# A gated attention and mixture-of-experts block on one core: the opening laid out anew, statistics moved between steps and engines, the second norm one step and y's addition three steps later

## The chip, the core and the metric

The kernel runs on one core of one Trainium2 chip. Five engines work side by side, each through its own list of instructions in order, and wait for each other through semaphores: TensorE (PE in the profile; PEld is its weight load), VectorE (DVE), ScalarE (ACT), GpSimd (POOL) and SyncE (SP), which only issues transfers. Times are device microseconds (us) of the core, from the profiler or from runs without it; lower is better.

## The reference, cut to what matters

```python
def _layernorm(x, axis=-1, eps=1e-05):
    m = jnp.mean(x, axis=axis, keepdims=True)
    v = jnp.var(x, axis=axis, keepdims=True)
    return (x - m) / jnp.sqrt(v + eps)

# x (32, 128, 128); weight = ctx (32, 128, 128); layer_idx (128,)
w = weight[layer_idx]
x = x + tanh(g_xattn[0]) * einsum('bsd,sod->bso', _layernorm(x), w)

xt = _layernorm(x).reshape(n, d)
shared = relu(xt @ sW1 + sb1) @ sW2 + sb2
probs = softmax(xt @ router_W + router_b)          # 15 experts
top_p, top_i = top_k(probs, 3)
cw = zeros((n, 15)).at[arange(n)[:, None], top_i].set(top_p)
h = relu(einsum('nd,edh->neh', xt, eW1) + eb1)
ye = einsum('neh,ehd->ned', h, eW2) + eb2
x = x + tanh(g_ffn[0]) * (shared + einsum('ned,ne->nd', ye, cw))
```

So each of 128 positions has its own 128 x 128 matrix, picked by an index out of 32, and each of 4096 tokens goes through a shared expert and 15 experts with a gate each (zero for all but three).

## The kernel before

The 128 positions are cut into 8 chunks (c = 0 to 7) of 16 positions by 32 batches, 512 tokens each. A chunk goes through 16 **steps** u, one per expert (u = 0 is the shared one). Products keep float32 precision by splitting each operand into a rounded part (hi) and the rest (lo), three matmuls per product.

In a step `first(c, u)` makes z = W1 x for expert u (three matmuls, into one of four PSUM banks), `scale(c, u)` on VectorE applies relu, bias and the expert's gate (t), ScalarE rounds it (`hi_t`), GpSimd or, in four steps a chunk, VectorE takes the difference (`low`, t_lo), and five steps later (`LAG`) `second` adds the expert's output to `y_bank`. `first` waits until `scale` has left the bank of four steps ago.

Beside that runs the work for other chunks, at the steps that the tables `AB_1` to `B_USUAL` name (one entry per piece, the number is the step), and `plan(c)` says which tables hold in chunk c. For chunk c + 3: statistics of x (`stats1`, `means1`, `rsqrt1` on GpSimd, `shift1`) and the gather of its matrices. For chunk c + 2: first norm, its transposes (`transpose1`, `copy1`), the product with the picked matrices (`cross`, 16 small matmuls into `att_bank`, 32 records in the trace), the addition (`add`), statistics and `norm2`. For chunk c + 1: transposes of the second norm (`transpose2`, `hi`, `lo`), router logits, exponentials, top three, gates, their transposes and copies (`transpose3`, `copy3`). `copy_y` takes y of chunk c - 1 out of its bank, `y_transpose(c)` and `y_add(c)` give the steps at which TensorE turns it back and VectorE adds it into `out_sb`.

An engine does all this in program order. SyncE's queue is one more such list. In its loop (lines 314 to 326) each chunk c has, in this order: the first 8 gathers of chunk c + 3 (each copies one 64 KB matrix from `ctxT`, waiting before the first for `att_done`), `store(c - 1)` (waits for `out_ready`, which y's addition sets), `write_gates(c + 1)` to DRAM, four of the five `spread_gates(c + 1, ...)` back to all partitions, the other 8 gathers of chunk c + 3 and the last spread. A gather needs registers loaded with indices, too.

Before the loop lies the opening, written out by hand: load of the 32 matrices, 8 times four transposes of them (`transpose_ctx`) and copies into `ctxT` by ScalarE and VectorE, statistics and norm of chunks 0 and 1, picks of the matrices of chunk 0 (VectorE and ScalarE) and chunk 1 (ScalarE), then norm, router and gates of chunk 0, with four gates spread by TensorE (`spread_directly`), the others through DRAM. `keep_awake` issues transposes that nobody reads. `w1_raw`, the first expert weights, shares the memory of `gates_all`.

```python
            for c in range(NCHUNK):
                if c + 3 < NCHUNK:
                    gather(c + 3, range(0, POS // 2))
                if c > 0:
                    store(c - 1)
                if c + 1 < NCHUNK:
                    write_gates(c + 1)
                    spread_gates(c + 1, range(0, len(GROUP) - 1))
```

## Time and profile before

| | us |
|---|---|
| median of 3 runs (264.43 to 266.1) | 265.49 |
| the profiled execution's own time | 262.7 |
| its span, first to last instruction | 260.9 |
| TensorE busy | 236.8 (91%) |
| VectorE busy | 187.3 (72%) |
| GpSimd busy | 156.3 (60%) |
| ScalarE busy | 139.9 (54%) |

The page cuts the span into 40 slices of 6.5 us and prints per engine the busy share in tenths (9 is 90% or more), and for TensorE the granted clock (PEclk, tenths of full speed; it has two levels, 1.2 and 2.4 GHz). Matmuls overlap in the records, so durations of single ones add up to more than the busy time. In a timeline row "[1.38 <-issue]" is idle time of that engine before the row and what ended it; "issue" means that the profile shows nothing it waited for, which is where a transfer's landing can stand. SPq rows are SyncE's issues of transfers: their duration is that of issuing.

### The profile page before, as it was taken

The numbers are of one execution on the slowest core, as the hardware profiler recorded it, in microseconds if no ns is written. First come the engines' busy times: TensorE is split into PE (matmuls) and PEld (weight loads), VectorE is DVE, ScalarE is ACT, GpSimd is POOL, SyncE is SP. The second block draws the span as 40 slices with busy tenths as digits, with TensorE's granted clock in tenths as the row PEclk, the third lists the DMA queues.
The fourth block names the chain that finished last, engine by engine and source line by source line (L and its number), as shares of the span: only waits on it lengthen the run. The fifth ranks groups of instructions, "written<-read, shape, count | busy, mean of one in ns | idle before, by whom it ended". The sixth has DMA issues, their size and how long they took to land.

```text
span 260.9 us, 4773 instructions
## 1 busy us (share of the span) xinstructions
PE 236.8 (91%) x1339; PEld 191.2 (73%) x1339; DVE 187.3 (72%) x552; ACT 139.9 (54%) x277; POOL 156.3 (60%) x153
## 2 busy tenths in 40 slices
PE   7479867599788999799999999999999999999992
PEld 7467635478566888688888888888888878887881
DVE  1666768884886897399759975997599688744661
ACT  1057677432556369328842885288526754554431
POOL 2305158752882578438953795379635965698730
PEclk9977988989999999999999999999999999999998
DMA  7991139531695039905980598049703921790101
GB/s 253 286 267 56 53 119 360 142 101 31 214 375 182 5 90 368 331 22 154 383 273 3 145 378 287 2 140 335 258 3 115 425 108 34 215 401 4 44 0 40
DMA packets 28236, 45.69 MB, mean 175 GB/s; under 512 B 4121, under 2 KB 20794, under 8 KB 26162
## 3 DMA queue, kind: packets, MB, share of 16 engines
q1 hardware_dynamic: 27824, 44.99, 52.2%
q10 hardware_dynamic: 386, 0.39, 0.5%
q8 instruction: 11, 0.18, 0.3%
q14 instruction: 15, 0.12, 0.2%
HBM read 36.73 MB, written 2.34 MB: 150 GB/s over the span
## 4 chain that ended last, share of the span: by engine, by line
PE 63%; issue 10%; POOL 10%; DVE 9%; ACT 4%; DMA 2%; ACTq 1%; DVEq 0%; POOLq 0%
POOL t_lo L398 9%; PE z L555 8%; PE y_bank L584 8%; PE y_bank L582 8%; PE y_bank L583 8%; PE z L557 8%; PE z L556 8%; DVE t_all L1114 2%; PE att_bank L477 2%; DMA x_sb<-in_x 2%; DVE bn L930 1%; PE flip_bank L448 1%; PE z L645 1%; PE z L434 1%; PE small_bank L631 1%
## 5 line engine op out<-in xcount | busy, mean ns | idle before, releaser
L398 POOL TENSOR_TENSOR t_lo<-t_all,t_hi 128x512 fp32r<-128x512 f32 x98 | 127.2, 1310 | 67.9 <-ACT t_hi L826 66.0
L1114 DVE SCALAR_TENSOR_TENSOR t_all<-z,neg_b1T,gates_all 128x512 f32<-128x512 f32 x120 | 88.0, 742 | 38.3 <-PE z L557 34.6
L826 ACT ACTIVATE t_hi<-t_all 128x512 fp32r<-128x512 f32 x128 | 79.1, 627 | 67.4 <-DVE t_all L1114 65.6
L555 PE MATMUL z<-x_hi,w_hi 128*128 128x512 f32 x126 | 53.5, 424 | 2.4 <-DVE t_all L1114 2.4
L582 PE MATMUL y_bank<-t_hi,w_hi 128*128 128x512 f32 x128 | 51.4, 401 | 0.4 <-POOL t_lo L398 0.4
L584 PE MATMUL y_bank<-t_lo,w_hi 128*128 128x512 f32 x128 | 51.2, 400 | 0.0
L583 PE MATMUL y_bank<-t_hi,w_lo 128*128 128x512 f32 x128 | 50.9, 397 | 0.0
L557 PE MATMUL z<-x_hi,w_lo 128*128 128x512 f32 x126 | 50.0, 397 | 0.0
L556 PE MATMUL z<-x_lo,w_hi 128*128 128x512 f32 x126 | 49.6, 394 | 0.0
L555 PEld LDWEIGHTS z<-x_hi,w_hi 128*128 128x128 f32 x126 | 24.1, 191 | 8.3 <-POOL w_lo L384 2.4
L582 PEld LDWEIGHTS y_bank<-t_hi,w_hi 128*128 128x128 f32 x128 | 24.3, 190 | 6.0 <-issue 0.8
L584 PEld LDWEIGHTS y_bank<-t_lo,w_hi 128*128 128x128 f32 x128 | 24.3, 190 | 5.7
L583 PEld LDWEIGHTS y_bank<-t_hi,w_lo 128*128 128x128 f32 x128 | 24.4, 190 | 5.4
L557 PEld LDWEIGHTS z<-x_hi,w_lo 128*128 128x128 f32 x126 | 23.9, 190 | 5.5
L556 PEld LDWEIGHTS z<-x_lo,w_hi 128*128 128x128 f32 x126 | 24.1, 191 | 4.0
L1123 DVE TENSOR_TENSOR t_lo<-t_all,t_hi 128x512 fp32r<-128x512 f32 x30 | 23.2, 775 | 3.9 <-ACT t_hi L826 3.9
L734 ACT ACTIVATE xn<-x_sb,shift,rstd 128x128 f32<-128x128 f32 x28 | 12.2, 483 | 3.0 <-DVE shift L1020 2.7
L722 ACT ACTIVATE xn<-x_sb,shift,rstd 128x128 f32<-128x128 f32 x24 | 10.4, 483 | 3.4 <-DVE shift L942 3.4
L930 DVE BATCH_NORM_STATS2 bn<-x_sb 128x6 f32<-128x128 f32 x32 | 6.9, 278 | 5.6 <-DMA x_sb<-in_x 5.6
L362 POOL TENSOR_TENSOR rstd<-var_eps,minus_half 128x4 f32<-128x4 f32 x8 | 9.3, 1163 | 0.7
L517 PE MATMUL small_bank<-router_parts,x_hi 128*128 128x32 f32 x32 | 6.9, 244 | 2.6 <-issue 2.6
L477 PE MATMUL att_bank<-ctx_of_pos,xnT 128*32 128x128 f32 x224 | 7.6, 275 | 1.4 <-issue 1.4
(142 smaller groups left out, 266.4 us busy)
## 6 DMA issues: line engine op xcount, KB each, us to landing
gates_all<-gates_scratch SPq DMA_DIRECT2D x16, 1024.0 KB, 7.5
gates_all<-gates_scratch SPq DMA_DIRECT2D x14, 512.0 KB, 4.8
ctx_of_pos<-ctxT SPq DMA_DIRECT2D x96, 64.0 KB, 4.4
gates_all<-gates_scratch SPq DMA_DIRECT2D x8, 768.0 KB, 8.7
gates_all<-in_ctx SPq DMA_DIRECT2D x4, 512.0 KB, 5.4
x_sb<-in_x SPq DMA_DIRECT2D x28, 64.0 KB, 2.9
out_dram<-out_sb SPq DMA_DIRECT2D x28, 64.0 KB, 1.7
gates_all<-in_L_ffn_eW SPq DMA_DIRECT2D x1, 512.0 KB, 6.5
```

What stands on the lines that cost most here:

```text
L398: pool.tensor_tensor(t_lo[n][:, :], t[n], t_hi[n][:, :].bitcast(F32), ALU.subtract).then_inc(t_lo_made_pool, 1)
L477: mm = nc.tensor.matmul(att_bank[32 * q:32 * q + 32, i * D:(i + 1) * D], xnT[:, i, 32 * q:32 * q + 32], ctx_of_pos[c % 2][:, TILES * q + i ...
L555: nc.tensor.matmul(zu, w1_hi[:, u, :], x2_hi[p][:, :], start=True, stop=False)
L556: nc.tensor.matmul(zu, w1_hi[:, u, :], x2_lo[p][:, :], start=False, stop=False)
L557: nc.tensor.matmul(zu, w1_lo[:, u, :], x2_hi[p][:, :], start=False, stop=True).then_inc(z_done, 1)
L582: nc.tensor.matmul(y_bank[:, :], w2_hi[:, u, :], t_hi[n][:, :], start=c == 0 and u == 0, stop=False)
L583: nc.tensor.matmul(y_bank[:, :], w2_lo[:, u, :], t_hi[n][:, :], start=False, stop=False)
L584: mm = nc.tensor.matmul(y_bank[:, :], w2_hi[:, u, :], t_lo[n][:, :], start=False, stop=ends)
L734: last = nc.scalar.activation(xn2[:, i, :], x_sb[:, c * TILES + i, :], ACT.Identity, bias=shift2[:, i:i + 1], scale=rstd2[:, i:i + 1])
L826: nc.scalar.activation(t_hi[n][:, :], t[n], ACT.Copy).then_inc(t_hi_made, 1)
L1114: nc.vector.scalar_tensor_tensor(t[n], z[u % Z_BANKS][:, :], neg_b1T[:, u:u + 1], gates_all[:, u - 1, :], ALU.max, ALU.mult).then_inc(t_re ...
L1123: nc.vector.tensor_tensor(t_lo[n][:, :], t[n], t_hi[n][:, :].bitcast(F32), ALU.subtract).then_inc(t_lo_made_dve, 1)
```

## The change

1. **Steps.** y's transposes move to step 8, y's addition from step 7 to step 10 (in chunk 1 it stays at 9). `norm2` of the usual chunk moves from 10 to 11, `stats2` from 7 to 8, the statistics `stats1` and `means1` of chunk c + 3 from steps 9 and 10 to 1 and 2. In chunks 0 and 1 most pieces of the tables move by one to four steps.
2. **Shifts.** `shift1` and `shift2` (minus mean times root) are made by GpSimd in two small operations, no longer by VectorE in one.
3. **Router.** Top three are found on the logits, beside the exponentials, and the exponentials of the chosen are kept by a comparison; the separate maximum is gone.
4. **Opening.** x of chunk 0 is loaded ahead of the matrices, half of it by SyncE. Norm, transposes and product of chunk 1 come later; its 16 matrices are gathered by SyncE instead of picked by ScalarE. VectorE picks 12 of chunk 0's, ScalarE 4. tanh stands behind the picks. The first four experts' matmuls start together; two banks serve the direct spreads. `w1_raw` lies in the last 16 tiles of `x_sb`, so x of chunks 4 to 7 is loaded after the low parts are made, and the first spreads through DRAM don't wait for them. In chunk 0 step 1's t_lo goes to GpSimd.
5. **Offsets.** The biases of the second product are summed by TensorE in PSUM.

```diff
-    A_USUAL = dict(norm1=0, transpose1=3, copy1=3, cross=4, add=5, stats2=7, rsqrt2=9, shift2=10, norm2=10)
-    B_USUAL = dict(transpose2=0, hi=0, lo=1, router=3, logits=4, exps=4, choose=5, transpose3=9, copy3=8)
+    LATE = dict(stats1=1, means1=2, rsqrt1=2)
+    A_USUAL = dict(norm1=0, transpose1=3, copy1=3, cross=4, add=5, stats2=8, rsqrt2=10, norm2=11)
+    B_USUAL = dict(transpose2=0, hi=0, lo=1, router=3, logits=4, exps=4, top3=5, sums=6, gates=7, transpose3=9,
+                   copy3=8)
...
     def y_transpose(c):
-        return 8 if c == 1 else 6
+        return 8
 
     def y_add(c):
-        return 9 if c == 1 else 7
+        return 10 if c > 1 else 9
...
-        w1_raw = early[:, NMAT * P:NMAT * P + NE * H].rearrange("p (e h) -> p e h", e=NE)
+
+        w1_raw = x_sb[:, NTILE - NE:NTILE, :]
+        X_EARLY = (NTILE - NE) // TILES
...
+            load_x(sp, 0, (0, 1))
             for n in range(CTX_LOADS):
...
-                if n == CTX_LOADS - 2:
-                    load_x(sp, 1)
-            sp.dma_start(scales_in[:, 0:1], g_xattn.partition_broadcast(P)).then_inc(scales_loaded, 16)
-            sp.dma_start(scales_in[:, 1:2], g_ffn.partition_broadcast(P)).then_inc(scales_loaded, 16)
+            load_x(sp, 1)
...
+            sp.wait_ge(idx_ready, 1)
+            gather(1)
             load_x(sp, 2)
+            write_gates(0)
+
+            sp.wait_ge(ctx_transposed, CTX_BANKS)
+            spread_gates(0, range(DIRECT, len(GROUP)))
             load_x(sp, 3)
-            sp.wait_ge(idx_ready, 1)
-            sp.wait_ge(ctx_copied_act, CTX_BANKS // 2)
-            sp.wait_ge(ctx_copied_dve, CTX_BANKS // 2)
-            gather(2, range(0, 10))
-            write_gates(0)
-
-            sp.wait_ge(ctx_transposed, CTX_BANKS)
-            spread_gates(0, range(DIRECT, DIRECT + 1))
+            gather(2)
             sp.wait_ge(w1_lo_dve, len(W1_LO_DVE))
             sp.wait_ge(w1_lo_pool, len(W1_LO_POOL))
-            spread_gates(0, range(DIRECT + 1, len(GROUP)))
-            gather(2, range(10, POS))
-            for c in range(4, NCHUNK):
+            for c in range(X_EARLY, NCHUNK):
                 load_x(sp, c)
...
+                pool.tensor_scalar(neg_mean2[:, :], mean_var2[:, :, 0], -1.0, None, ALU.mult).then_inc(ln2_neg_mean, 1)
+                pool.wait_ge(ln2_rstd, c)
+                pool.wait_ge(ln2_neg_mean, c)
+                pool.tensor_tensor(shift2[:, :], neg_mean2[:, :], rstd2[:, :], ALU.mult).then_inc(ln2_shift, 1)
...
-            def first_two():
+            def first_four():
 
                 pe.wait_ge(first_hi, 2)
                 pe.wait_ge(w1_hi_made, 1)
-                for u in range(2):
+                pe.wait_ge(biases_copied, 2)
+                for u in range(Z_BANKS):
                     nc.tensor.matmul(z[u][:, :], w1_hi[:, u, :], x2_hi[0][:, :], start=True, stop=False)
...
-                if m == 3:
-                    transpose_xn(0)
-                if m == 5:
-                    transpose_xn(1)
+            transpose_xn(0)
+            keep_awake(6, y_bank)
             cross_first(0)
             cross_first(1)
-            keep_awake(14, z[3])
+            keep_awake(20, z[3])
             transpose_first(0)
...
-            for n in range(6, POS):
-                last = pick(1, n)
-            last.then_inc(picked_second, 1)
+            norm1(1, 0)
+            norm1(1, 1)
```

How the lists of two engines change. First VectorE in a usual chunk, from the end of the gates of the next chunk (`L1087`, `L1083` after the change) to y's addition, the row that writes `out_sb` (`t_all` rows are scales, one per step; `bn2` and `mean_var2` statistics for the second norm; `t_lo` is low). Before:

```order
L1087 TENSOR_TENSOR gates_tok<-gates_tok 128x4x15
L1008 BN_STATS bn<-x_sb 128x6 x2
L1095 SCALAR_TENSOR_TENSOR out_sb<-small_bank,scales,x_sb 128x512
L1114 SCALAR_TENSOR_TENSOR t_all<-z,neg_b1T,gates_all 128x512
L1008 BN_STATS bn<-x_sb 128x6 x2
```

After:

```order
L1083 TENSOR_TENSOR gates_tok<-gates_tok 128x4x15
L1110 SCALAR_TENSOR_TENSOR t_all<-z,neg_b1T,gates_all 128x512
L1009 BN_STATS bn<-x_sb 128x6 x2
L1110 SCALAR_TENSOR_TENSOR t_all<-z,neg_b1T,gates_all 128x512
L1009 BN_STATS bn<-x_sb 128x6 x2
L1016 BN_AGGR mean_var<-bn 128x2 x4
L1110 SCALAR_TENSOR_TENSOR t_all<-z,neg_b1T,gates_all 128x512
L1119 TENSOR_TENSOR t_lo<-t_all,t_hi 128x512
L1091 SCALAR_TENSOR_TENSOR out_sb<-small_bank,scales,x_sb 128x512
```

Three scales (steps 8, 9 and 10), the whole of the second norm's statistics and one low now stand between the gates and y's addition; before, half a statistics group did.

Second SyncE ahead of its loop, around the write of chunk 0's gates (`gates_scratch`), with the last gather before it (`ISA` sets an address register) and what follows. Before:

```order
L254 ISA
L254 DMA ctx_of_pos<-ctxT 128x128
L261 DMA gates_scratch<-gatesT 15x512
L271 DMA gates_all<-gates_scratch 128x2048
L271 DMA gates_all<-gates_scratch 128x1536
L271 DMA gates_all<-gates_scratch 128x2048
L250 TENSOR_LOAD idx
```

After:

```order
L261 ISA
L261 DMA ctx_of_pos<-ctxT 128x128
L244 DMA x_sb<-in_x 32x512 x4
L268 DMA gates_scratch<-gatesT 15x512
L278 DMA gates_all<-gates_scratch 128x2048
L278 DMA gates_all<-gates_scratch 128x1536
L278 DMA gates_all<-gates_scratch 128x2048
L244 DMA x_sb<-in_x 32x512 x4
L254 TENSOR_LOAD idx
```

Ahead of the write stood 10 gathers, which belong to chunk 2, and all 8 pieces of x for chunks 2 and 3; now it is 16 gathers, which belong to chunk 1, and the 4 pieces of x for chunk 2. Behind it follow x of chunk 3, all 16 gathers of chunk 2 (6 of them before), then as before x of chunks 4 to 7 and the loop.

## Rows read from the trace of the kernel before

**Rows 1.** The page, granted clock of TensorE in 40 slices:
```profile
PEclk9977988989999999999999999999999999999998
```
**Rows 2.** Busy time by windows: window, length, busy per engine, clock, DMA share, GB/s:
```profile
90.00:100.00 10.00, 10.00 (x49) 8.02 (x48) 8.52 (x27) 6.87 (x13) 7.20 (x8) 1.00 0.48 135
100.00:110.00 10.00, 8.62 (x72) 6.98 (x71) 5.31 (x11) 6.18 (x13) 6.69 (x6) 1.00 1.04 369
```
**Rows 3.** Timeline of the opening: start, duration, engine, line, operation, count, idleness before:
```profile
8.73 0.88 DVE L930 BATCH_NORM_STATS2 bn<-x_sb 128x6 f32<-128x128 f32 x4 [5.60 <-DMA x_sb<-in_x]
...
11.11 0.66 DVE L959 COPY ctxT<-z 128x512 f32<-128x512 f32 x1
...
11.68 1.10 DVE L950 TENSOR_SCALAR xn<-x_sb,mean_var,rstd 128x128 f32<-128x128 f32 x4
...
12.62 1.09 ACT L834 ACTIVATE ctxT<-z 128x512 f32<-128x512 f32 x2 [1.53 <-issue]
...
18.36 1.18 DVE L1189 COPY ctx_of_pos<-ctxT 128x128 f32 x8 [0.22 <-DVE ctxT L959]
...
25.41 0.74 PE L564 MATMUL z<-x_hi,w_hi 128*128 128x512 f32 x2 [0.47 <-ACT x_hi L751]
...
31.01 0.22 DVE L1087 TENSOR_TENSOR gates_tok<-gates_tok 128x60 fp32r<-128x60 f32 x1
```
**Rows 4.** Timeline of chunk 0, TensorE at the router of chunk 1:
```profile
49.10 0.25 PE L517 MATMUL small_bank<-router_parts,x_hi 128*128 128x32 f32 x1 [2.63 <-issue]
```
**Rows 5.** Timeline of SyncE's queue, opening and chunk 0:
```profile
13.00 4.82 SPq L240 DMA_DIRECT2D x_sb<-in_x  x8
22.05 6.38 SPq L254 DMA_DIRECT2D ctx_of_pos<-ctxT  x10
34.46 0.38 SPq L261 DMA_DIRECT2D gates_scratch<-gatesT  x1
36.08 2.82 SPq L271 DMA_DIRECT2D gates_all<-gates_scratch  x3
...
44.46 9.18 SPq L240 DMA_DIRECT2D x_sb<-in_x  x16
```
**Rows 6.** Chain of waits, product of chunk 3: start, duration, what:
```profile
84.53 1.01 PE att_bank L477 x32
```
**Rows 7.** Timeline of SyncE's queue, chunks 0 and 1:
```profile
64.86 0.38 SPq L261 DMA_DIRECT2D gates_scratch<-gatesT  x1
...
90.40 3.43 SPq L279 DMA_DIRECT2D out_dram<-out_sb  x4
...
95.52 1.77 SPq L271 DMA_DIRECT2D gates_all<-gates_scratch  x4
98.19 5.08 SPq L254 DMA_DIRECT2D ctx_of_pos<-ctxT  x8
```
**Rows 8.** Timeline of TensorE in chunk 2, product of chunk 4:
```profile
107.89 1.08 PE L477 MATMUL att_bank<-ctx_of_pos,xnT 128*32 128x128 f32 x32 [1.38 <-issue]
```
**Rows 9.** Timeline of SyncE's queue, chunk 2:
```profile
116.79 1.75 SPq L279 DMA_DIRECT2D out_dram<-out_sb  x4
...
120.25 1.99 SPq L271 DMA_DIRECT2D gates_all<-gates_scratch  x4
```
**Rows 10.** Timeline, TensorE and VectorE at step 10 of chunk 2, and chunk 5's product:
```profile
116.98 0.47 PE L555 MATMUL z<-x_hi,w_hi 128*128 128x512 f32 x1
...
119.56 0.73 DVE L1114 SCALAR_TENSOR_TENSOR t_all<-z,neg_b1T,gates_all 128x512 f32<-128x512 f32 x1
...
134.12 1.08 PE L477 MATMUL att_bank<-ctx_of_pos,xnT 128*32 128x128 f32 x32
```
**Rows 11.** Busy time by windows, within chunk 0 (columns as in rows 2):
```profile
52.00:54.00 2.00, 2.00 (x6) 1.52 (x6) 1.89 (x7) 0.82 (x2) 0.69 (x1) 0.50 0.52 114
```
**Rows 12.** VectorE's shift of the second norm: count, shortest/median/longest ns, first and last start:
```profile
L1020 DVE SCALAR_TENSOR_TENSOR shift<-mean_var,rstd x7: 154/164/1248, 41.9 to 199.5; 128x4 f32<-128x4 f32 x7
```
**Rows 13.** The gathers' line, from issue to landing:
```profile
DMA to landing us min/median/max: 1.8/4.4/7.4
```

More of the change, by code:

```diff
@@ L409, in _ @@
             pool.wait_ge(gates_done, 1)
-            pool.wait_ge(w2_lo_dve, 1)
             for n in range(len(W2_LO_POOL)):
                 lo_w2(n)
-            for n in range(4, len(W1_LO_POOL)):
-                lo_w1(n)
             for c in range(NCHUNK):
                 for u in range(NE):
+                    if c == 0 and u in (4, 5):
+                        lo_w1(u)
                     for f, at_step in plan(c):
@@ L438, in transpose_xn @@
             def transpose_xn(c):
-                bank = SECOND_FLIP if c == 1 else flip_bank
-                if c < 2:
-                    pe.wait_ge(xn_early, c + 1)
+                if c == 0:
+                    pe.wait_ge(xn_early, 1)
+                elif c == 1:
+                    pe.wait_ge(first_lo, 1)
+                    pe.wait_ge(ln1_done, 2)
                 else:
@@ L629, in offsets @@
                     pe.wait_ge(logits_summed, 4)
+                    nc.tensor.matmul(small_bank[:, OFF_COL:OFF_COL + NE], b2rows[:, :], ident[0:NE, 0:NE],
+                                     start=True, stop=False)
                 for e in es:
                     mm = nc.tensor.matmul(small_bank[:, OFF_COL + e:OFF_COL + e + 1], w2_raw[:, e + 1, :],
-                                          biasT[:, 0, e:e + 1], start=True, stop=True)
+                                          b1T[:, e:e + 1], start=False, stop=e == E - 1)
                 if es[-1] == E - 1:
@@ L680, in _ @@
                         offsets(range(5 * (u - 11), 5 * (u - 10)))
-                    if c == 0 and u in (5, 6):
-                        spread_directly(u - 3)
+                    if c == 0 and u == 5:
+                        second(0, 0)
+                        spread_directly(2)
+                    if c == 0 and u == 6:
+                        spread_directly(3)
                     if c > 0 and u == LAG:
@@ L703, in _ @@
                         transpose_y(c - 1)
-                    if c == 0 and u == NE - 1:
+                    if c == 1 and u == 0:
                         transpose_offsets()
@@ L743, in copy_xnT @@
                     act.wait_ge(att_done, c - 1)
-                bank = SECOND_FLIP if c == 1 else flip_bank
-                nc.scalar.activation(xnT[:, :, :].rearrange("p i t -> p (i t)"), bank[:, :], ACT.Copy)\
+                nc.scalar.activation(xnT[:, :, :].rearrange("p i t -> p (i t)"), flip_bank[:, :], ACT.Copy)\
                   .then_inc(xnT_copied, 1)
@@ L895, in _ @@
                         copy_spread(u + 1)
-                    if c == 0 and u == 1:
+                    if c == 0 and u == 2:
                         hi_w2(8, 16)
@@ L1042, in shift_logits, with top_three, sum_exps @@
                 dve.wait_ge(logits_summed, 2 * c + 1)
[L1043 removed]
+                nc.vector.tensor_tensor(logits[:, :, 0:E], logits[:, :, 0:E], parts[:, :, 1, 0:E], ALU.add)\
                   .then_inc(logits_summed, 1)
                 dve.wait_ge(logits_summed, 2 * c + 2)
[L1046 to L1051 removed]
+                for i in range(TILES):
+                    last = nc.vector.max(top8[:, i, :], logits[:, i, 0:E])
+                last.then_inc(top8_done, 1)
+                dve.wait_ge(top8_done, c + 1)
+                if c > 0:
+                    dve.wait_ge(exps_done, c)
+                nc.vector.tensor_tensor(shifted[:, :, :], logits[:, :, 0:E], top8[:, :, 0:1].to_broadcast([P, TILES, E]),
+                                        ALU.subtract).then_inc(logits_shifted, 1)
+            def top_three(c):
+                nc.vector.memset(top8[:, :, TOPK:8], NO_LOGIT).then_inc(top3_kept, 1)
+                dve.wait_ge(top3_kept, c + 1)
+                for i in range(TILES):
+                    last = nc.vector.match_replace(struck[:, i, :], top8[:, i, :], logits[:, i, :], CHOSEN)
+                last.then_inc(top3_struck, 1)
+            def sum_exps(c):
                 dve.wait_ge(exps_done, c + 1)
@@ L1186, in _ @@
             for i in range(TILES):
-                for q in (0, 1):
+                for q in range(3):
                     n = TILES * q + i
@@ L1249, in _ @@
                             shift_logits(f)
-                        for n, part in enumerate((probabilities, top_three, gates)):
-                            if at.get("choose") == u - n:
-                                part(f)
+                        if at.get("top3") == u:
+                            top_three(f)
+                        if at.get("sums") == u:
+                            sum_exps(f)
+                        if at.get("gates") == u:
+                            gates(f)
                     if c > 0 and u == y_add(c):
```

280 lines of the change are left out of this document (124 added, 156 removed).

## The prediction

> **What bounds the kernel now.** I read the page first, then the busy time by windows, the chain of work that ended last and the timeline of each stall in it. The granted clock shows digits of 7 and 8 only in the first nine of 40 slices and in the last, so before 59 us [rows 1]. In windows of 10 us it is busy 10.00 of 10.00 from 80 to 250 us, with one exception: 100 to 110, at 8.62 [rows 2]. So chunks 2 to 7 are bound by TensorE's own work, and a product (`cross`, one chunk's 16 small attention matmuls) follows the product before at about 26 us (107.89 to 134.12 [rows 8, 10]). What an edit can give back lies before 80 us, and in that one hole. What it can take lies anywhere, once something is later than TensorE.
>
> The hole has a cause that can be read. The product of chunk 4 starts at 107.89 after 1.38 us of idleness, "issue" as releaser [rows 8]. Of its four conditions three (xnT copied, x1 of chunk 3, gates of chunk 2) were met before; the fourth is the landing of 16 gathered matrices. SyncE's queue, which works strictly in order, shows why they are late: store of chunk 0 at 90.40, spreads at 95.52, second half of the gather at 98.19 for 5.08 us [rows 7]. That half waits behind the store, and the store waits for y's addition. First spread to last landing: 107.89 - 95.52 = 12.3 us.
>
> **Part 1: y's addition from step 7 to step 10 (chunks 2 to 7).** Nothing is added to VectorE; the instruction goes behind scale 10 and low 9. But SyncE's loop is unchanged, so the store, the next chunk's gates, four spreads and eight gathers all queue behind it. Before, in chunk 2: store 116.79, spreads 120.25, so 3.46 for store, gates and their way through memory [rows 9], product of chunk 5 at 134.12 with no idleness [rows 10]. The gap from spreads to product is 13.87, so slack is 13.87 - 12.3 = 1.6.
> After: z of step 10 starts at 116.98 and takes some 0.95. Earliest: 117.93 + scale 0.75 + low 0.7 + addition 0.75 and two hops = 120.2. Latest: VectorE is where it was, scale 10 at 119.56 [rows 10], so 121.8. I take 121.1, as the two statistics groups and the shifts leave this stretch, but the gates' small operations stay. The store moves by 121.1 - 116.8 = 4.3. Chain: 121.1 + 3.46 + 12.3 = 136.9, against 134.1. TensorE stalls 2.8 us. This happens where a gather is behind the store: chunks 2, 3 and 4, hurting the products of chunks 5, 6 and 7. Chunk 1 keeps its step 9. Three stalls of 2.8: **+8.4**. Bounds: the half gather's issue ends 7.75 after the first spread [rows 7] and a matrix lands 1.8 to 7.4 after its issue [rows 13]; with 120.2 and 1.8 the data is there at 133.2, no stall; with 121.8 and no slack it is 5.0. So 0 to 15 in all.
> A rule speaks for the low end. The Trainium skill ("DMA: Bandwidth & Descriptors", section on the anatomy of one DMA) fits a transfer with 2.0 us plus bytes at 436 GB/s, for GpSimd's queue; spreads and half gather, 3.4 MB, would be an estimate of 9.8 us instead of the 12.3 that the trace shows. By it the stall would be 0.2 and this term under 1.
>
> **The clock after a stall.** TensorE idles 2.63 us before 49.10 [rows 4]; at 52 to 54 the granted clock is 0.50 [rows 11], 1.2 instead of 2.4 GHz. That window alone loses 0.5 x 2 = 1.0, and the stretch is a little longer than it; I take 1.5, at most 1.7. After the idleness of 1.38 none shows (1.38 lies in a window of clock 1.00 [rows 2, 8]). 2.8 is nearest to 2.63. After the first two stalls the queue sets the pace and hides most of it; after the last it counts in full. **+1.5**, bounds 0 and 3 x 1.7 = 5.
>
> **Part 2: the opening.** ScalarE's first copy of a transposed bank waited for tanh and 24 index registers until 12.62; VectorE's picks of matrices began at 18.36, the first expert matmul at 25.41, gates were complete at 31.23 [rows 3]. In the new order tanh stands behind the picks and ScalarE needs 4 indices; x of chunk 0 is asked for first, so statistics start at about 7.5 instead of 8.73. Statistics 0.9 + 0.4, four copies at 0.7 and the norm of 1.1 [rows 3] on VectorE, with short waits for the rows' roots, end at about 12.9. Then 12 picks at 1.18 / 8 = 0.15 instead of 8 (+0.6): 4.8 us earlier in all. From the picks on the chain is the old one, with statistics of chunk 1 (0.9 + 0.4) and the router's split before the first matmul, which now also waits for the biases: about 21.7, and gates at 27.4 instead of 31.2 (the exponentials are no longer between logits and top three). The transposed gates are then copied at 29.7, where SyncE wrote them at 34.46 [rows 5]. Without other limits chunk 0 gains more: spreads no longer wait for the weights' low parts, the router of chunk 1 (49.10 [rows 4]) needs no full stop. I get its first router matmul at 47.0, now two steps later in the program, and the end of chunk 0 some 7 us earlier.
>
> **Part 3: what the opening costs SyncE.** The 16 picks of chunk 1 that ScalarE made become 16 gathers in the queue. Rates: gather 6.38 / 10 = 0.64, x 9.18 / 16 = 0.57 [rows 5]. The queue after its loads (13.0): registers 1.6, gather 10.2, x 2.3 = 27.1; waits for gates to 29.7; write and memory 1.6, three spreads 2.8, x 2.3, registers and gather 11.8, x of four chunks 9.2, registers 0.8 and half gather 5.1 [rows 7]: 63.3. Only then can gates of chunk 1 be written; before, that was at 64.86 [rows 7]. TensorE could have them at about 60. So of 7 us won, VectorE's step 1 of chunk 1 sees 3.5, and the product of chunk 3 needs 63.3 + 1.6 + 12.3 = 77.2 against 84.53 [rows 6], where TensorE by itself would be at 84.53 - 7 = 77.5 or a little sooner. Gain there 7.0 by TensorE, 7.3 by the queue, if VectorE catches up. In chunk 1 the gates now precede y's addition in step 9 (+1.1), against which the store took 3.43 [rows 7], as long as store, write and the way through memory together in chunk 2 [rows 9]. At the product of chunk 4 I take **-6.6**. Bounds: the queue without its wait for gates gives -9; if VectorE does not catch up, -3.
>
> **Part 4: statistics, shifts, norms.** The shift goes to GpSimd: two small operations more, about 0.5 us for each of two per chunk, none on VectorE. VectorE's shift takes 0.16 as a rule and up to 1.25 [rows 12], and this spread leaves VectorE. Second norm one step later, chunk statistics earlier: their consumer is in the next chunk. All of it hides under TensorE's saturated steps: 0; if GpSimd were late, its t_lo would stall TensorE, at most 0.5 a chunk.
>
> **Sum.** -6.6 + 8.4 + 1.5 = +3.3. The profiled execution took 262.7 (span 260.9 and 1.8 around it), so 266.0; it is 2.8 below the median of the runs, 265.49, so there 265.5 + 3.3 = 268.8. All below is on that median.
>
> **Rivals.**
> A. *The gathers are not late: faster.* The landing of chunk 1's gather, 12.3, comes after a queue that had been slow; if later ones land 10 to 10.5 after the spreads, a stall is 0.5 to 1. Price: -6.6 + 3 x 0.75 = -4.3: 261.2. Point of decision: 10.9 us from spread to landing (the three stalls then sum to 4, net -2.6). For it: issue ends at 7.75 and the least landing is 1.8. Against: the only visible case [rows 7, 8].
> The rule of the Trainium skill named in Part 1 ("DMA: Bandwidth & Descriptors") would bring this rival's result.
> B. *Gains and losses cancel.* Stalls of 1.5 to 2, no clock loss: -6.6 + 5.3 = -1.3 or, with clock, near 0: 265.
> C. *The opening gives little.* VectorE, started late in chunk 1, holds TensorE, or the opening idles enough to run at half clock: -3 + 8.4 + 1.5 = +7: 272.5. For it: the clock's digits of 7 and 8 all lie in the opening and chunk 0 [rows 1]. Against: warming matmuls were raised from 16 to 34.
>
> **How the numbers follow.** Forecast 0.50, A 0.15, B 0.20, C 0.15. Range: from A's point to beyond C, 261.5 to 273.5. About 1% (2.65 us) is what can be told from no change. Faster by more is A: 0.15. Within 1%: B and a tenth from the forecast's low side: 0.30. Slower: the rest, 0.55.
>
> **What would show it.** First expert matmul near 21.7; SyncE's write of chunk 1's gates near 63; idleness before the products of chunks 5, 6, 7 of about 2.8 each, with gathers issued 4 us later against the product than before, and half clock behind some. If those three holes are absent, Part 1 is wrong and the time falls to 261. If the write of chunk 1's gates follows the transposes directly, Part 3 is wrong. If chunks 2 to 7 show other holes, on GpSimd's t_lo, Part 4 is.

## The result and the profile after

| | before | after |
|---|---|---|
| median of the runs beside each other (4 and 4) | 264.96 | 275.76 |
| lowest and highest of them | 262.97, 266.1 | 273.92, 277.99 |
| ratio, 95% interval | | 1.042 (1.036 to 1.049): slower |
| the profiled execution's own time, and its span | 262.7, 260.9 | 277.99, 276.2 |
| granted clock of the span | 0.971 | 0.948 |

The change costs 10.8 us by the medians; 3.3 were forecast. Executions of one kernel lie some 4 us apart, and with the same instructions up to there the product of chunk 3 starts at 83.47 here and at 79.66 in e1_add_back below, so places before 100 us are compared between executions with care. The profiled execution of after is the longest of its four, that of before (262.7) is shorter than its four: these two are 15.3 us apart.

The page of after, busy time, and the slices of TensorE and its clock, against [rows 1]:

```profile
PE 247.2 (90%) x1358; PEld 196.2 (71%) x1358; DVE 184.3 (67%) x528; ACT 137.8 (50%) x261; POOL 163.0 (59%) x182
...
PE   7698949999789979999499996999699999999993
...
PEclk9999986869979999999979997999989999999998
```

TensorE's 4, 6 and 6 in slices 20, 25 and 29 are new, and in the same slice or the next the clock stands at 7 or 8 (the 7 in slice 28 has no hole just ahead of it). Timeline of after, TensorE, the products of chunks 3 to 7 (the last one in part), against [rows 6, 8, 10]:

```profile
83.47 1.08 PE L491 MATMUL att_bank<-ctx_of_pos,xnT 128*32 128x128 f32 x32
...
107.43 1.08 PE L491 MATMUL att_bank<-ctx_of_pos,xnT 128*32 128x128 f32 x32
...
137.99 1.93 PE L491 MATMUL att_bank<-ctx_of_pos,xnT 128*32 128x128 f32 x32 [3.91 <-issue]
...
168.87 1.93 PE L491 MATMUL att_bank<-ctx_of_pos,xnT 128*32 128x128 f32 x32 [2.69 <-issue]
...
199.74 0.65 PE L491 MATMUL att_bank<-ctx_of_pos,xnT 128*32 128x128 f32 x8 [2.67 <-issue]
```

Three holes, before exactly the three products that the prediction named. They sum to 9.3 us, but the spacing of products tells more: 30.6, 30.9 and 30.9 us where it was 26.2. That is 13.7 us in all. The rest of the 15.3 is 2.1 from the last product to the end (76.5 us, before 74.3), less 0.5 at the product of chunk 4. And a product takes 1.93 instead of 1.08 us: TensorE resumes at 1.2 GHz (granted clock 0.60 from 168 to 172).

Timeline of after, SyncE's queue, the opening and chunks 0, 2 and 3, against [rows 5, 7, 9]:

```profile
15.61 11.00 SPq L261 DMA_DIRECT2D ctx_of_pos<-ctxT  x16
...
28.79 0.37 SPq L268 DMA_DIRECT2D gates_scratch<-gatesT  x1
...
54.49 5.00 SPq L261 DMA_DIRECT2D ctx_of_pos<-ctxT  x8
64.56 0.37 SPq L268 DMA_DIRECT2D gates_scratch<-gatesT  x1
...
120.83 1.75 SPq L286 DMA_DIRECT2D out_dram<-out_sb  x4
122.62 0.89 SPq L268 DMA_DIRECT2D gates_scratch<-gatesT  x1
124.67 1.78 SPq L278 DMA_DIRECT2D gates_all<-gates_scratch  x4
127.33 5.09 SPq L261 DMA_DIRECT2D ctx_of_pos<-ctxT  x8
...
152.93 1.75 SPq L286 DMA_DIRECT2D out_dram<-out_sb  x4
```

The store of chunk 1 follows the product at 107.43 by 13.4 us (before: 116.79 - 107.89 = 8.9), the spreads follow the store by 3.8, the next product follows the spreads by 13.3. Then the store of chunk 2 follows the product at 137.99 by 14.9. In the opening the queue's last gather is issued by 59.49, and SyncE then waits 5 us for the gates of chunk 1.

Timeline of after, TensorE in the opening and at the start of chunk 2, then GpSimd at 38 us, against [rows 3]:

```profile
21.13 1.18 PE L578 MATMUL z<-x_hi,w_hi 128*128 128x512 f32 x4 [0.22 <-ACT x_hi L770]
...
39.73 0.79 PE L568 MATMUL z<-x_hi,w_hi 128*128 128x512 f32 x1 [3.91 <-POOL w_lo L398]
...
99.99 0.63 PE L509 MATMUL flip_bank<-ident,xn 128*128 128x128 f32 x4 [1.81 <-ACT xn L754]
```
```profile
38.50 1.18 POOL L398 TENSOR_TENSOR w_lo<-x_sb,w_hi 128x256 fp32r<-128x256 f32 x1
```

The first expert matmul comes 4.3 us earlier than before (25.41). Then TensorE needs the low part of weights 8 and 9, which GpSimd now makes behind two t_lo, root and shift and a third t_lo: 3.91 us of idleness that before had no counterpart at this place. The 1.81 us before 99.99 come up again under e9_root_at_11.

### The profile page after: what moved, and what is told of

Same layout as the page of the kernel before. It is cut to its first block, busy times and chain, and to the rows that moved or that the text cites. A ratio compares the mean times of both kernels' runs of the same rounds, so it can differ in the third digit from the quotient of the medians.

```text
span 276.2 us, 4828 instructions
## 1 busy us (share of the span) xinstructions
PE 247.2 (90%) x1358; PEld 196.2 (71%) x1358; DVE 184.3 (67%) x528; ACT 137.8 (50%) x261; POOL 163.0 (59%) x182
## 4 chain that ended last, share of the span: by engine, by line
PE 59%; issue 11%; DVE 8%; DMA 8%; POOL 8%; ACT 4%; SPq 1%; DVEq 0%; POOLq 0%; ACTq 0%
PE z L568 8%; PE y_bank L597 8%; PE y_bank L599 8%; PE y_bank L598 8%; PE z L569 8%; PE z L570 8%; POOL t_lo L412 5%; DMA gates_all<-in_ctx 3%; PE att_bank L491 3%; DMA gates_all<-gates_scratch 3%; DVE t_all L1110 2%; DMA gates_scratch<-gatesT 1%; PE small_bank L651 1%; PE att_bank L544 1%; PE flip_bank L509 1%
## 5 line engine op out<-in xcount | busy, mean ns | idle before, releaser
L568 PE MATMUL z<-x_hi,w_hi 128*128 128x512 f32 x124 | 54.5, 440 | 3.9 <-POOL w_lo L398 3.9
L598 PE MATMUL y_bank<-t_hi,w_lo 128*128 128x512 f32 x128 | 51.5, 402 | 0.0
L569 PE MATMUL z<-x_lo,w_hi 128*128 128x512 f32 x124 | 50.4, 407 | 0.0
L568 PEld LDWEIGHTS z<-x_hi,w_hi 128*128 128x128 f32 x124 | 24.3, 196 | 10.8 <-POOL w_lo L398 4.3
L1119 DVE TENSOR_TENSOR t_lo<-t_all,t_hi 128x512 fp32r<-128x512 f32 x29 | 21.5, 742 | 4.1 <-ACT t_hi L845 4.1
L491 PE MATMUL att_bank<-ctx_of_pos,xnT 128*32 128x128 f32 x224 | 11.0, 358 | 9.3 <-issue 9.3
L491 PEld LDWEIGHTS att_bank<-ctx_of_pos,xnT 128*32 128x32 f32 x224 | 8.4, 142 | 12.2 <-issue 11.7
L742 ACT ACTIVATE xn<-x_sb,shift,rstd 128x128 f32<-128x128 f32 x28 | 12.1, 482 | 1.6 <-POOL shift L371 1.6
L754 ACT ACTIVATE xn<-x_sb,shift,rstd 128x128 f32<-128x128 f32 x28 | 12.1, 480 | 1.3 <-POOL shift L393 1.3
L361 POOL TENSOR_SCALAR var_eps<-mean_var 128x4 f32<-128x4 f32 x8 | 1.8, 227 | 12.6 <-DVE mean_var L948 12.3
L1080 DVE CAST gates_tok<-gates_tok 128x60 fp32r<-128x60 f32 x16 | 8.9, 597 | 0.3
```

What stands on the lines that cost most here:

```text
L491: mm = nc.tensor.matmul(att_bank[32 * q:32 * q + 32, i * D:(i + 1) * D], xnT[:, i, 32 * q:32 * q + 32], ctx_of_pos[c % 2][:, TILES * q + i ...
L568: nc.tensor.matmul(zu, w1_hi[:, u, :], x2_hi[p][:, :], start=True, stop=False)
L569: nc.tensor.matmul(zu, w1_hi[:, u, :], x2_lo[p][:, :], start=False, stop=False)
L598: nc.tensor.matmul(y_bank[:, :], w2_lo[:, u, :], t_hi[n][:, :], start=False, stop=False)
L742: last = nc.scalar.activation(xn[:, i, :], x_sb[:, m, :], ACT.Identity, bias=shift1[:, m:m + 1], scale=rstd1[:, m:m + 1])
L1119: nc.vector.tensor_tensor(t_lo[n][:, :], t[n], t_hi[n][:, :].bitcast(F32), ALU.subtract).then_inc(t_lo_made_dve, 1)
```

## The experiments

Medians in us, the kernel before beside them (its median 264.0 to 265.3). Runs of one kernel lie 2.8 to 6.7 us apart, so differences of one or two us between medians say little by themselves.

| run | what | us | ratio to before (95%) |
|---|---|---|---|
| after | the change | 275.76 | 1.042 (1.036 to 1.049) |
| e1_add_back | y's addition back | 261.14 | 0.989 (0.981 to 0.997) |
| e2_store_last | store behind the spreads | 262.15 | |
| e3_only_add_late | before, addition late | 282.25 | 1.067 (1.059 to 1.075) |
| e4_lo_ahead | GpSimd in chunk 0 | 274.9 | |
| e5_hole_filled | holes filled | 273.16 | 1.023 (1.012 to 1.035) |
| e6_add_at_9 | addition one step earlier | 265.2 | 1.005 (1.000 to 1.010) |
| e7_opening_pool | e1, GpSimd in chunk 0 | 263.39 | 0.994 (0.989 to 0.999) |
| e8_gates_step6 | e1, gates at 6 | 260.85 | 0.984 (0.979 to 0.988) |
| e9_root_at_11 | e8, root at 11 | 261.65 | 0.987 (0.978 to 0.995) |
| e10_opening_again | e9, opening | 259.43 | 0.981 (0.973 to 0.988) |
| e11_opening_filled | e9, opening filled | 260.29 | 0.989 (0.982 to 0.996) |
| e12_best | e11, store last | 259.13 | 0.976 (0.970 to 0.982) |

### Which part costs the time

**e1_add_back**

```diff
     def y_transpose(c):
-        return 8
+        return 8 if c == 1 else 6
...
-        return 10 if c > 1 else 9
+        return 9 if c == 1 else 7
```

> The changed kernel with y's transposes and addition back at steps 6 and 7 (8 and 9 in chunk 1); all else as changed. Theory Q (the queue): the store of chunk c-1 waits for y's addition and holds the gates, the spreads and the half gather behind it. Then the idleness of 3.91, 2.69 and 2.67 us before the products of chunks 5, 6 and 7 vanishes, these products follow each other at 26.2 instead of 30.9 us, and the time falls from 275.8 to 261 to 265. Rival N (the other edits of the usual chunk: second norm a step later, statistics moved, shifts on GpSimd): stalls stay, at least 270.

Measured 261.14. Its timeline, TensorE, products of chunks 4 to 7:

```profile
103.62 1.08 PE L491 MATMUL att_bank<-ctx_of_pos,xnT 128*32 128x128 f32 x32
...
130.20 1.08 PE L491 MATMUL att_bank<-ctx_of_pos,xnT 128*32 128x128 f32 x32
...
156.83 1.08 PE L491 MATMUL att_bank<-ctx_of_pos,xnT 128*32 128x128 f32 x32
...
183.47 1.08 PE L491 MATMUL att_bank<-ctx_of_pos,xnT 128*32 128x128 f32 x32
```

No hole is left. Rival N falls: the other edits together are a gain, 4.2 us by the medians (interval of the ratio 0.981 to 0.997). The spacing, 26.6, is not quite the old 26.2, though.

**e2_store_last**

```diff
-                if c > 0:
-                    store(c - 1)
                 if c + 1 < NCHUNK:
                     write_gates(c + 1)
...
                     spread_gates(c + 1, range(len(GROUP) - 1, len(GROUP)))
+                if c > 0:
+                    store(c - 1)
```

> The changed kernel with y's addition left at step 10, but SyncE's store moved from ahead of the gates to behind the last spread of its chunk. Theory Q: it is the store's place in the queue that matters, so the stalls vanish with the addition where it is: gates of the next chunk are written about 1.8 us after their transposes, products at 26.2 us from each other, 261 to 265. Rival V (the addition itself, at a crowded place of VectorE, or the landing of gathers beside other transfers, holds TensorE): no change, 274 to 277.

Measured 262.15 (259.97 to 264.27). SyncE's queue in its timeline, chunk 2, then VectorE's y addition there:

```profile
113.92 0.37 SPq L268 DMA_DIRECT2D gates_scratch<-gatesT  x1
115.47 1.98 SPq L278 DMA_DIRECT2D gates_all<-gates_scratch  x4
118.34 5.17 SPq L261 DMA_DIRECT2D ctx_of_pos<-ctxT  x8
...
124.19 1.90 SPq L286 DMA_DIRECT2D out_dram<-out_sb  x4
```
```profile
115.70 0.74 DVE L1091 SCALAR_TENSOR_TENSOR out_sb<-small_bank,scales,x_sb 128x512 f32<-128x512 f32 x1
```

The products of chunks 4 to 7 start at 103.06, 129.65, 156.38 and 183.13, with no idleness before them. y's addition follows the first by 12.6 us, as in the changed kernel (107.43 to 120.06), and costs nothing that the runs can tell from e1. This settles it: not the addition, but SyncE's wait for it, ahead of gates, spreads and gathers, is the loss. Rival V falls.

**e3_only_add_late** makes the same edit to the kernel before (transposes at 8, addition at 10 for c > 1).

> The kernel before with y's transposes at step 8 and its addition at step 10 in chunks 2 to 7, nothing else. Theory Q: the whole loss comes from this edit, three stalls of 3 to 4 us and half clock behind each: 13 to 16 us more than before, 278 to 281. The prediction's size for it was 9.9: 275. Rival N (the loss needs the other edits too): under 268.

Measured 282.25 (277.52 to 284.03), 16.9 us more than before and a little over the 278 to 281 expected. The profiled execution is the shortest of the four; its span is 14.8 us above that of before. Its timeline, TensorE:

```profile
108.48 1.08 PE L477 MATMUL att_bank<-ctx_of_pos,xnT 128*32 128x128 f32 x32
...
137.79 1.08 PE L477 MATMUL att_bank<-ctx_of_pos,xnT 128*32 128x128 f32 x32 [3.03 <-issue]
...
168.25 1.08 PE L477 MATMUL att_bank<-ctx_of_pos,xnT 128*32 128x128 f32 x32 [2.62 <-issue]
...
199.78 0.49 PE L477 MATMUL att_bank<-ctx_of_pos,xnT 128*32 128x128 f32 x9 [3.49 <-issue]
```

The edit alone is enough. The first period is 29.3: 3.1 above 26.2, close to the 2.8 forecast. The next are 30.5 and 31.5 (in the last, the spreads came 1.3 us later behind the store than in the others). So the first stall was sized rightly here, and what follows it wasn't. Why the median lies 2 us above the 14.8 of the profiled execution, no trace shows.

### What a stall costs beyond its idleness

**e5_hole_filled**: in `cross`, the wait for the gathers moved behind the others, and ahead of it

```diff
+                if c > 4:
+                    keep_awake(22, att_bank)
+                pe.wait_ge(ctx_gathered[c % 2], 16 * POS * ((c + 1) // 2))
```

> The changed kernel, y's addition still at step 10, with 22 transposes that nobody reads ahead of the wait for the gathers of chunks 5, 6 and 7: TensorE works about 2.6 us of the stall instead of idling. Theory C (clock in the loop): the granted clock stays at 1.00 behind the product, which takes 1.08 instead of 1.93 us; the store then follows the product after 13.4 instead of 14.9 us, so the next products follow at 29.3 instead of 30.9 us. Gain 0 at the first stall, 1.5 at each of the next two and 1.3 behind the last: about 4 us, 271 to 272.5. Rival (the prediction: the queue's pace hides the clock but for the last): gain at most 1.5, 274 to 275.

Measured 273.16, 2.6 below the change; the intervals (1.012 to 1.035, 1.036 to 1.049) just don't touch, but the single runs overlap (271.14 to 277.02 against 273.92 to 277.99). The windows around the product of chunk 5 (137.99 in after, 139.40 here), first of after, then of this kernel:

```profile
136.00:140.00 4.00, 2.01 (x33) 1.66 (x33) 0.00 (x0) 0.21 (x1) 2.29 (x2) 0.76 0.88 319
140.00:144.00 4.00, 4.00 (x15) 3.23 (x16) 2.43 (x12) 0.63 (x1) 0.00 (x0) 0.82 0.11 32
```
```profile
136.00:140.00 4.00, 3.13 (x46) 2.89 (x50) 1.42 (x6) 1.11 (x3) 3.87 (x4) 1.00 1.05 378
140.00:144.00 4.00, 4.00 (x35) 3.15 (x24) 2.55 (x12) 0.63 (x1) 0.00 (x0) 1.00 0.30 91
```

The clock stays at 1.00 behind all three products (from 136 to 144, 168 to 176 and 196 to 204; in after it was 0.60 from 168 to 172 and 0.64 from 200 to 204), and the store follows its product after 13.4 us three times (139.40 to the row below, 169.79 to 183.19, 199.17 to 212.59), as at the undisturbed product of chunk 4, instead of 14.9. SyncE's queue in its timeline:

```profile
152.80 1.76 SPq L286 DMA_DIRECT2D out_dram<-out_sb  x4
154.61 0.46 SPq L268 DMA_DIRECT2D gates_scratch<-gatesT  x1
157.74 1.77 SPq L278 DMA_DIRECT2D gates_all<-gates_scratch  x4
```

That is theory C's mechanism. Its size, 4 us, was not quite reached: in this execution (276.45 us, among its longest) the periods are 30.5, 30.4 and 29.4, as the write of the gates took 3.1 us on its way where 1.65 is usual, and the first spread-to-product gap was 13.3. What makes this execution long lies earlier: from the product of chunk 4 (108.89) to the end it takes 165.5 us, after 168.8. So the gain is 3.3 by these two traces and 2.6 by the medians, between the rival's 1.5 and the 4.

**e6_add_at_9**: `y_add` returns 9 for every chunk.

> The changed kernel with y's addition at step 9 instead of 10 in chunks 2 to 7 as well. Theory L (a loop: product, addition, store, gates, spreads, half gather, product): store one step of 1.4 to 1.5 us earlier, 11.9 us behind the product; 11.9 + 3.4 + 12.4 = 27.7 us from product to product against the 26.6 that TensorE needs, so stalls of 1.1 to 1.5 us. If these are too short to cost clock, the time is 261.1 + 3 x 1.1 = 264.5 to 266; if they cost it as the long ones do, 268 to 270.

Measured 265.2. Its timeline, TensorE:

```profile
104.82 1.08 PE L491 MATMUL att_bank<-ctx_of_pos,xnT 128*32 128x128 f32 x32
...
132.42 1.08 PE L491 MATMUL att_bank<-ctx_of_pos,xnT 128*32 128x128 f32 x32 [0.95 <-issue]
...
160.64 1.08 PE L491 MATMUL att_bank<-ctx_of_pos,xnT 128*32 128x128 f32 x32 [1.54 <-issue]
```

Periods of 27.6, 28.2 and 27.9 (27.7 expected), holes of 0.95 to 1.54 and the product at its full rate behind them. From step 7 to 9 the cost is 4 us, from 9 to 10 another 10.6. The edge lies where the loop outgrows TensorE's period. Beyond it each us of delay counts three times, and the longer stalls also take the clock, 1.3 to 1.5 us each: together these account for most of the 10.6, not for all of it.

### What is left in the opening and in the router

**e4_lo_ahead** on the changed kernel (shown, with `rsqrt2=5` in `AB_1`), **e7_opening_pool** on e1 (both `lo_w1` ahead of GpSimd's loop, `dve_lo(0)` again [0, 1, 5], `rsqrt2=4`):

```diff
-                    if c == 0 and u in (4, 5):
-                        lo_w1(u)
+                    if c == 0 and u in (3, 5):
+                        lo_w1(4 if u == 3 else 5)
```

> The changed kernel with GpSimd's order in chunk 0 altered: the low part of the first expert weights 8 and 9 at step 3 instead of 4, and the second norm's root and shift of chunk 1 at step 5 instead of 3. Theory G: the opening's gain is lost where TensorE waits 3.91 us for that low part (39.73) and then runs at half clock for 5 us; both go, the product of chunk 3 comes at 79 to 81 instead of 83.5 and the time falls by 3 to 5 us, to 271 to 273. Rival W (chunk 0 and 1 are held by the spread gates, VectorE or the queue): another wait takes its place, the product of chunk 3 stays at 83 and the time at 275 to 276.

> The kernel of e1_add_back with GpSimd's work in chunk 0 ordered otherwise: both low parts of the weights 8 to 11 directly behind those of the second weights, step 1's t_lo on VectorE again, the root of chunk 1's second norm at step 4. Theory G: the wait of 3.91 us at 39.82 for that low part falls to under 1 and the half clock behind it goes, 2 to 4 us less: 257 to 259. Rival: the next wait (t_lo at step 3 or 4, or the second norm of chunk 1) takes its place, as it did with 5.17 us in e4_lo_ahead: 260 to 262.

Neither gained clearly: 274.9 (272.66, 272.67, 277.13 and 278.38) against 275.76, and 263.39 against 261.14 of e1, above what both theory and rival expected. One row from TensorE's timeline of e4, then one of e7:

```profile
44.25 1.09 PE L509 MATMUL flip_bank<-ident,xn 128*128 128x128 f32 x4 [5.17 <-ACT xn L754]
```
```profile
44.71 1.09 PE L509 MATMUL flip_bank<-ident,xn 128*128 128x128 f32 x4 [3.27 <-ACT xn L754]
```

The wait for the low part is gone and others have taken its place. They are not the same. In e4 the norm waits for GpSimd's shift, which this very edit made later (its root starts at 39.41, in after at 35.15). In e7 the shift is ready by 39.15, and ScalarE's norm starts only at 42.41, behind a t_hi that had waited 1.86 us for VectorE's scale. So GpSimd is not the only engine without slack here.

**e8_gates_step6**: in e1 the transposes of the gates wait in every chunk. TensorE's weight load in e1:

```profile
139.13 0.41 PEld L544 LDWEIGHTS att_bank<-ident,gates_tok 128*112 128x112 f32 x4 [0.45 <-DVE gates_tok L1083]
```

```diff
-    B_USUAL = dict(..., top3=5, sums=6, gates=7, ...
+    B_USUAL = dict(..., top3=5, sums=6, gates=6, ...
```

> The kernel of e1_add_back with gates at step 6 instead of 7 of the usual chunk. In e1_add_back TensorE's transposes of the gates (step 9) wait for VectorE's last part of them, and products follow at 26.6 us against 26.22 before. Theory S (the router's new steps): that wait of about 0.24 us per chunk goes, six chunks, 1.4 us less: 259 to 260, products at 26.35. Rival (the pace comes from elsewhere, such as the statistics or GpSimd's shifts): still 26.6, 261.

Measured 260.85. Products of chunks 4 and 5 in its timeline:

```profile
104.47 1.08 PE L491 MATMUL att_bank<-ctx_of_pos,xnT 128*32 128x128 f32 x32
...
130.82 1.08 PE L491 MATMUL att_bank<-ctx_of_pos,xnT 128*32 128x128 f32 x32
```

The spacing is 26.35, exactly as expected of theory S. The difference in time (260.85 against 261.14, where 259 to 260 was expected) is too small for the runs to tell; the spacing is the evidence.

**e9_root_at_11**: `rsqrt2=11` instead of 12 in `A_3`. In e8, ScalarE's and TensorE's timeline show the wait:

```profile
94.71 0.88 ACT L754 ACTIVATE xn<-x_sb,shift,rstd 128x128 f32<-128x128 f32 x2 [1.33 <-POOL shift L393]
```
```profile
97.02 0.63 PE L509 MATMUL flip_bank<-ident,xn 128*128 128x128 f32 x4 [1.82 <-ACT xn L754]
```

> The kernel of e8_gates_step6 with the second norm's root and shift of chunk 3 (in chunk 1) on GpSimd at step 11 instead of 12. There ScalarE waits 1.33 us for GpSimd's shift and TensorE 1.82 us (97.02) for the norm behind it, at the first step of chunk 2. Theory P (shifts on GpSimd, priced at nothing by the prediction, cost this): the root comes one t_lo of 1.3 us earlier, the hole falls to 0.5 or less and the time by 1.3 to 1.8: 259 to 259.6. Rival (the norm is late by VectorE's statistics or ScalarE's own order): hole and time unchanged, 260.9.

The hole fell from 1.82 to 0.38 (99.98, same row), so theory P holds for the place. The time did not fall (261.65, 258.79 to 263.8). In the profiled execution a hole of 0.69 opened before the product of chunk 4, whose gathers are behind the store of chunk 0, and TensorE spent a long stretch at half clock. Inconclusive for the time. One of its windows:

```profile
62.00:66.00 4.00, 4.00 (x11) 3.01 (x11) 1.14 (x3) 0.00 (x0) 0.72 (x1) 0.50 0.02 4
```

**e10_opening_again** (first diff, with `norm2=6` in `AB_1`) and **e11_opening_filled** (second), both on e9:

```diff
+            lo_w1(4)
             for c in range(NCHUNK):
...
-                    if c == 0 and u in (4, 5):
-                        lo_w1(u)
+                    if c == 0 and u == 5:
+                        lo_w1(5)
```
```diff
+                if c == 0 and u == 8:
+                    keep_awake(28, z[0])
+                if c == 0 and u in (4, 6, 8):
+                    pe.wait_ge(w1_lo_pool, u // 2 + 1)
...
```

> The kernel of e9_root_at_11 with the low part of weights 8 and 9 ahead of GpSimd's first t_lo, that of 10 and 11 at step 5, and chunk 1's second norm at step 6 instead of 7. Theory G: the wait of 3.91 us at 39.7 shrinks to about 1.6 (now for t_lo of step 3), no long wait behind it, less half clock: the product of chunk 2 at 52 to 53.5 instead of 54.4 to 55.2, time 1.5 to 3 us below e9_root_at_11. Rival (as in e4_lo_ahead and e7_opening_pool another wait of 3 us or more appears, then VectorE is what holds chunk 0): no gain.

> The kernel of e9_root_at_11 with 28 transposes that nobody reads (3.3 us) into the free bank ahead of the wait of 3.91 us for the low part of weights 8 and 9. Theory C (clock): nothing comes earlier at 39.7, but the half clock of 5 to 6 us behind it goes, 2 to 2.6 us less: product of chunk 2 at 52 to 53; time 2 us below e9_root_at_11. Rival (half clock there has another cause, or the following waits take the gain): 0 to 0.5.

259.43 and 260.29, 2.2 and 1.4 below e9, with intervals that overlap. Of e10 one row from TensorE's timeline, two from SyncE's and one from VectorE's, the scale of step 1 of chunk 1, which is the first to need one of that chunk's gates; then the same scale in e1; then two rows of e11, TensorE:

```profile
38.79 0.47 PE L598 MATMUL y_bank<-t_hi,w_hi 128*128 128x512 f32 x1 [2.15 <-POOL t_lo L412]
```
```profile
55.43 5.00 SPq L261 DMA_DIRECT2D ctx_of_pos<-ctxT  x8
60.48 0.63 SPq L268 DMA_DIRECT2D gates_scratch<-gatesT  x1
```
```profile
66.39 0.75 DVE L1111 SCALAR_TENSOR_TENSOR t_all<-z,neg_b1T,gates_all 128x512 f32<-128x512 f32 x1 [6.49 <-DMA gates_all<-gates_scratch]
```
```profile
66.83 0.75 DVE L1110 SCALAR_TENSOR_TENSOR t_all<-z,neg_b1T,gates_all 128x512 f32<-128x512 f32 x1 [3.39 <-DMA gates_all<-gates_scratch]
```
```profile
35.36 3.22 PE L669 MATMUL z<-ident 128*128 128x128 f32 x28
...
39.42 0.49 PE L572 MATMUL z<-x_hi,w_hi 128*128 128x512 f32 x1 [0.84 <-POOL w_lo L398]
```

In e10 the waits are shorter (2.15, then 0.29 for the norm), and theory G holds for the place: the product of chunk 2 comes at 50.84 (54.39 in e1), TensorE's first matmul of chunk 1 at 57.71 (61.25). But VectorE can't get past step 0 of chunk 1 without that chunk's gates. TensorE transposed them at 55.87, SyncE writes them at 60.48, directly behind its last gather, and VectorE waits 6.49 us for their spreads and goes on at 66.39, hardly sooner than in e1. TensorE then stands 3.95 us before 68.91, and the clock is 0.50 from 70 to 82. So the gain of chunk 0 ends at the queue and the gates' way through memory.

In e11 the weights still arrive at 39.4, but TensorE resumes at full rate. It is 1.6 us ahead of e1 one step later and level with it at step 13, so the product of chunk 2 comes at 54.34, not at the 52 to 53 expected. Its profiled execution, with a granted clock of 0.993 over the span, took 255.85; its longest run took 262.52. Filling doesn't prevent every later fall of the clock. That an execution at nearly full clock takes 256 shows what the clock costs this kernel: some 4 us against the median.

**e12_best**: e11 with the store behind the spreads as in e2.

> The kernel of e11_opening_filled (the changed kernel with y's addition back at 7, gates at step 6, chunk 3's second root at step 11, 28 filling transposes in the opening) with SyncE's store behind the last spread as in e2_store_last. Theory Q: the product of chunk 4, which still waited 0.55 to 0.69 us in e9_root_at_11 and e10_opening_again, no longer waits, and nothing else changes: 0.5 us below e11_opening_filled where that wait shows, 257 to 260, and clearly below the kernel before (about 264.5). Rival (the store, now behind 8 gathers, comes too late for the next use of its buffer): new waits of VectorE at y's addition, 262 or more.

Measured 259.13, ratio 0.976 (0.970 to 0.982): faster than both kernels. The product of chunk 4, 103.37 in its timeline, comes without idleness, and no new wait shows at y's addition. In the profiled execution of e11 that product (100.21) didn't wait either, so what the store's place adds here is not shown.

## Why the prediction was right in direction and short in size

Forecast +3.3; measured +10.8. Split by e1: y's addition +14.6 (forecast 9.9 with its clock), all else -3.8 (forecast -6.6). So of the 7.5 us missing, 4.7 belong to y's addition and 2.8 to the opening and the router. A step failed in each: the clock in the first, VectorE's catching up in the second.

**Part 1, the stalls: place and cause right, size 2.3 us short.** The store moved by 4.5 us (13.4 behind the product, 8.9 before; forecast 4.3). Spread to product: 13.3, 12.5 and 12.5 in after, 12.5, 12.4 and 12.1 in e3, where 12.3 was taken. The estimate of 9.8 that the prediction worked out from the Trainium skill ("DMA: Bandwidth & Descriptors", anatomy of one DMA) is not borne out here: none of the six gaps is under 12. Product to product in e3 was 29.3, as 13.4 + 3.4 + 12.5 gives; the forecast of 2.8 meant 29.0. In after the first period was 30.6, as its spreads and its gathers both came late once. The summed term of 8.4 compares with (29.3 + 30.5 + 31.5) - 3 x 26.2 = 12.7 in e3 and 13.7 in after. Of these 13.7, the clock is 3.0 (next paragraph), so the stalls themselves were 10.7.

**The clock: the step that failed.** The text said "After the first two stalls the queue sets the pace and hides most of it; after the last it counts in full." The first half is wrong. What sets the pace is a loop: product (step 4), six steps up to y's addition (step 10), store, gates, spreads, half gather, next product. Those six steps are TensorE's own pace, right behind the stall. Half clock there makes the addition late and with it the queue: 14.9 instead of 13.4 us from product to store. So each stall pays for its clock, 1.5 us, and the one behind the last is paid in the tail: from the last product to the end 76.5 us in after, 75.1 in e1. Two times 1.5 and 1.3 is 4.3, where 1.5 was put down. e5 shows the mechanism by taking most of it away. The lower bound of "0" was wrong for the same reason, but the upper bound of 5 held.

**Part 2, the opening: right in e1.** First expert matmul 21.13 (forecast 21.7), write of chunk 0's gates 28.79 (29.7), router of chunk 1 at 47.51 (47.0). At step 7 TensorE was 7.2 us ahead (33.77 against 41.01 before), at step 12 6.0 (52.47 against 58.47), in spite of the 3.91 us that it stood for GpSimd's low part. "The end of chunk 0 some 7 us earlier" came true in e1, where TensorE begins chunk 1 at 61.25 instead of 69.04. In the profiled execution of after, with the same instructions up to there, it was 65.15, behind 50 to 60 us at a clock of 0.66.

**Part 3, the queue: two readings failed.** The queue was free at 59.49, not at 63.3: it had its gates 0.9 us sooner, three spreads took 1.30, not 2.82, and 16 pieces of x 7.50, not 9.18. So it wasn't the limit here; the gates of chunk 1 followed their transposes by 1.3 us, in after (written at 64.56) and in e1 (60.67), the sign that the prediction had named for Part 3 being wrong. Only in e10, where TensorE was still earlier, did the queue hold them. The other reading cost more. The gates were written 4.2 us earlier than before in e1, as the router of chunk 1 now comes later in the program, while TensorE was 7.8 earlier. VectorE then waited 3.39 us for the spreads, its scale of step 1 came 5.0 us earlier (66.83, before 71.86), and TensorE's lead shrank from 7.8 at the first step of chunk 1 to 4.8 at the product of chunk 3 (79.66, where 77.2 was forecast). "7.3 by the queue, if VectorE catches up" therefore failed: VectorE did not catch up with TensorE, and what the gates had won was about all that was left. That the router's later place is the reason is read from the traces; no run moved it back. How 7.0, 7.3, 1.1 and 3.43 make the -6.6 the prediction doesn't say. The product of chunk 4 came at 103.62 in e1, a gain of 4.3, and at 107.43 in after, a gain of 0.5: the first is near the bound of 3 that stood for "if VectorE does not catch up", the second below it.

**Part 4, shifts and router: not zero.** In chunk 1 TensorE loses 1.8 us to GpSimd's shift (e9 shows it by moving the root), so the lead is down to 2.9 us in e1 just behind it; the 1.38 us of idleness that before had at its product of chunk 4 brought it back to 4.3. And products are 26.6 apart in e1 against 26.2; the transposes' wait for gates is 0.27 of that (e8 shows it by removing it). "All of it hides" overlooked that the gates' operations, spread over steps 5 to 7, end after TensorE has reached the transposes of step 9, and that ScalarE's norm has its own consumer at the next chunk's first step.

**The rivals.** A (gathers in time) and B (cancel) did not occur. C came nearest: small gain up to chunk 4, all three stalls. Its 272.5 was still short by the clock. The measured 275.76 lies above the range's 273.5; the range was closed at a sum in which the clock stood once.

## What to carry to other kernels

A queue that works in order passes on the latest of its waits, so price an edit by what stands behind the wait, not by the edit: here the same late addition costs 15 us or nothing, depending on whether the store stands ahead of or behind the spreads. When a stall becomes part of a loop, write down the whole loop, and ask of each part whether it slows down because of the stall; the engine's clock is such a part. And a gain in an opening is worth no more than what the next stage can start with: here TensorE came to chunk 1 up to 11 us earlier, but VectorE couldn't go on in it before its gates had gone through memory, so follow each input of the next stage, not the busiest engine alone.

## What the runs showed that was not expected

- **Half clock without idleness.** In e9 the granted clock is 0.50 from 54 to 66 us in windows in which TensorE is busy 4.00 of 4.00. The idleness of 3.9 us lies 14 us earlier, and one of 0.44 at 50.75 is the last before it. In e8, with the same work there, the clock is 0.59 from 50 to 54, as in e9 (0.60), but 1.00 from 54 to 66. What decides it was not found.
- **Where a stall begins to cost clock.** Holes of 0.95 to 1.54 us (e6) left the following product at 1.08 us; those of 2.67 to 3.91 in after made it 1.93. In e3, behind 3.03 and 2.62, the product itself still took 1.08 and the fall came just after it (the whole stretch from product to store took 14.6 us instead of 13.4), and behind 3.49 it took 1.47. Holes filled with 2.6 us of transposes kept the clock at 1.00 at all three places.
- **The best kernel is limited by this.** Runs of e12 spread from 255.94 to 262.68 with the same instructions; the shortest has a granted clock of 0.993, the longest 0.963.
